# Start-up of a two-stream retention kernel: who normalises the first tile, and when weights and biases of later stages are prepared

**Profiler page.** How to read it: one execution, slowest core, us unless ns; L and a number is a source line. 1 busy time by engine, 2 the same in 40 slices (tenths; PEclk the granted TensorE clock), 3 DMA queues, 4 the chain that set the end, 5 groups by cost and what they waited for, 6 DMA issues and landing times.

```text
span 750.7 us, 31101 instructions
## 1 busy us (share of the span) xinstructions
PE 719.2 (96%) x12992; PEld 606.3 (81%) x12992; DVE 607.8 (81%) x2229; ACT 501.0 (67%) x947; POOL 328.1 (44%) x390
## 2 busy tenths in 40 slices
PE   4799999999999999999999999999999999999974
PEld 3777788888888888888888888888888888888863
DVE  4677778888888888888888888888888888888767
ACT  3576577677766577776767767666777667777620
POOL 6422225255363535425462462635345264634532
PEclk9799999999999999999999999999999999999996
DMA  5010000001010100101000010101001010010000
GB/s 171 3 30 2 3 3 3 3 2 31 2 31 3 31 3 3 30 3 30 3 27 7 3 30 3 32 3 30 4 2 31 3 30 3 6 28 2 17 16 28
DMA packets 19483, 13.06 MB, mean 17 GB/s; under 512 B 784, under 2 KB 18576, under 8 KB 19344
## 3 DMA queue, kind: packets, MB, share of 16 engines
q1 hardware_dynamic: 17616, 9.49, 4.4%
q10 hardware_dynamic: 1728, 1.59, 0.7%
HBM read 6.88 MB, written 4.19 MB: 15 GB/s over the span
## 4 chain that ended last, share of the span: by engine, by line
PE 93%; DVE 3%; issue 1%; DMA 1%; ACT 0%; POOL 0%; POOLq 0%; DVEq 0%; ACTq 0%
PE R L459 18%; PE F L500 16%; PE F L488 6%; PE F L319 5%; PE RET L488 5%; PE F L311 5%; PE R L311 5%; PE F L315 4%; PE F L312 4%; PE R L315 4%; PE R L312 4%; PE F L512 3%; PE RET L474 2%; PE F L474 2%; PE R L512 2%; PE RET L319 2%
## 5 line engine op out<-in xcount | busy, mean ns | idle before, releaser
L1159 POOL TENSOR_TENSOR rs<-vv,power 128x4 f32<-128x4 f32 (+1 forms) x144 | 127.5, 885 | 352.7 <-DVE vv L793 331.0
L1022 DVE TENSOR_TENSOR S<-R,con 128x256 f32<-128x256 f32 (+1 forms) x224 | 127.0, 570 | 53.1 <-PE R L459 46.9
L459 PEld LDWEIGHTS R<-qd,kx 32*128 32x128 f32 x4096 | 127.5, 188 | 34.0 <-DVE S L1022 14.2
L459 PE MATMUL R<-qd,kx 32*128 32x128 f32 (+3 forms) x4096 | 141.6, 275 | 5.9 <-DVE S L1022 3.9
L685 ACT ACTIVATE S<-R 128x384 f32<-128x384 f32 x192 | 91.3, 491 | 65.0 <-PE R L459 60.2
L500 PE MATMUL F<-w,hid 128*128 128x128 f32 x992 | 119.0, 278 | 0.0
L500 PEld LDWEIGHTS F<-w,hid 128*128 128x128 f32 x992 | 113.1, 192 | 1.3
L1155 POOL TENSOR_TENSOR X<-X,row 128x512 f32<-128x512 f32 x64 | 82.0, 1282 | 35.8 <-DVE Z L787 23.0
L709 ACT ACTIVATE hid<-F,f1bias 128x512 f32<-128x512 f32 x128 | 84.4, 686 | 4.8 <-PE F L315 2.7
L591 ACT ACTIVATE z_h<-F 128x512 fp32r<-128x512 f32 x64 | 38.3, 598 | 73.6 <-PE F L319 73.6
L696 ACT COPY vx<-vb 32x512 f32<-32x512 f32 x128 | 78.3, 612 | 1.1
(11 more groups left out here) (118 smaller groups left out, 1399.0 us busy)
## 6 DMA issues: line engine op xcount, KB each, us to landing
xin<-x_dram SPq DMA_DIRECT2D x16, 256.0 KB, 3.9
out_dram<-OUT SPq DMA_DIRECT2D x15, 256.0 KB, 2.5
w<-ffn_w_dram ACTq DMA_DIRECT2D x2, 512.0 KB, 7.3
wp<-proj_w_dram ACTq DMA_DIRECT2D x1, 512.0 KB, 4.7
row<-rows_dram SPq DMA_DIRECT2D x1, 512.0 KB, 9.4
con<-consts_dram SPq DMA_DIRECT2D x1, 370.0 KB, 5.2
out_dram<-OUT SPq DMA_DIRECT2D x2, 128.0 KB, 1.8
wo_in<-reto_w_dram SPq DMA_DIRECT2D x1, 128.0 KB, 6.3
```

The costliest lines, as they stand in the source:

```text
L459: mm = nc.tensor.matmul(window(R[g][:, 0:S_TILE], c), kx[quad(g), t * CHUNKS + c, :, :], queries, start=True, stop=True, skip_group_check= ...
L1022: nc.vector.tensor_tensor(S[t][:, banks, 0:n], RB[:, banks, 0:n], causal, ALU.mult).then_inc(masked, 1)
L1159: nc.gpsimd.tensor_tensor(dst, src, power[:, 0:dst.shape[1]], ALU.pow).then_inc(done, 1)
```

**Old kernel.**

| what | value |
|---|---|
| median of 3 runs | 753.57 us (753.28 to 754.2) |
| profiled execution | 752.49 us, span 750.7 us |
| PE busy | 719.2 us, 96% |
| PEld busy | 606.3 us, 81% |
| DVE busy | 607.8 us, 81% |
| ACT busy | 501.0 us, 67% |
| POOL busy | 328.1 us, 44% |

**Computes.**

```python
def _forward(x, ...):
    for i in range(N_LAYERS):
        ln_x = layer_norm(x, ln1_g[i], ln1_b[i])
        q, k, v, xo = split(ln_x @ proj_w[i] + proj_b[i], 4)   # q, k, v by head
        scores = einsum('bhld,bhmd->bhlm', q, k) * D[None]     # D: gamma ** (l - m) for l >= m, else 0
        ret = einsum('bhlm,bhmd->bhld', scores, v)
        ret = ret * silu(xo)
        x = x + ret @ reto_w[i] + reto_b[i]
        h = layer_norm(x, ln2_g[i], ln2_b[i])
        x = x + gelu(h @ ffn1_w[i] + ffn1_b[i], approximate=False) @ ffn2_w[i] + ffn2_b[i]
    return layer_norm(x, lnf_g, lnf_b)

x = x + _forward(_layernorm(x), ...)
w = (weights >= 0.0) * 2.0 - 1.0
x = x + clip((_layernorm(x) @ w.T) * scale + bias, -100, 100)
```

**Change tried.** VectorE writes the first tile's Z1 instead of ScalarE, with the mean and the root. The projection weights are loaded one layer per transfer. VectorE's other weights (reto, sign) are made in the first turn before the second scores' masks, and the split of the FFN weight of layer 0 and the other biases after those masks; TensorE's bias products stand after the second scores instead of before the first. GpSimd splits the projection weight of layer 1 at the end of the first turn, makes the input copies at the end of the second and splits the FFN weight of layer 1 at the end of the third, each after that turn's gates. The waits for these follow.

```diff
--- before.py
+++ after.py
@@ -203,11 +203,11 @@
 
         ident = con[:, C_ID:C_ID + P]
         FIRST_PARAMS_IN = 16 * 3
-        PARAMS_IN = 16 * 5
+        PARAMS_IN = 16 * 6
 
 
         PREP_W, PREP_B, PREP_ALL = 1, 2, 9
-        PREP_POOL = 2 * 3
+        PREP_WP1, PREP_W11 = 3, 2 * 3
         IDENTITY = ACT.Identity
         V_DONE, K_DONE, XO_DONE = 2, 3, 4
 
@@ -330,6 +330,8 @@
             def project_high(r, n):
 
                 if n == 0:
+                    if (r.i, r.c) == (0, STREAMS):
+                        pe.wait_ge(prep_pool, PREP_WP1)
                     pe.wait_ge(z1_hok, r.count(1, 1))
                     if r.past():
                         pe.wait_ge(masked, r.count(MASKS, 0))
@@ -401,6 +403,8 @@
                     w = [slice(n * P, (n + 1) * P) for n in range(HC)]
                     for n in parts:
                         if n == 0:
+                            if (f.i, f.c) == (0, STREAMS):
+                                pe.wait_ge(prep_pool, PREP_W11)
                             pe.wait_ge(z2_hok, f.count(1, 1))
                             pe.wait_ge(z1_lok, f.count(1, 2) if has_r else f.count(1, 1))
                             if has_r:
@@ -532,8 +536,6 @@
                     last_product(tail)
                 if has_r:
                     by_token()
-                if has_r and not has_f:
-                    other_biases()
                 if has_f:
                     ffn1([0, 1])
                 if has_r:
@@ -551,12 +553,14 @@
                 if tail is not None and has_r:
                     last_product(tail)
                 if has_r and not has_f:
-                    pe.wait_ge(prep, PREP_ALL)
-                    pe.wait_ge(prep_pool, PREP_POOL)
+                    other_biases()
                 if has_r:
                     scores(2)
                     earlier_tiles(0)
                     earlier_tiles(1)
+                if has_r and not has_f:
+                    pe.wait_ge(prep, PREP_ALL)
+                if has_r:
                     earlier_tiles(2)
                     retention(0)
                     retention(1)
@@ -731,8 +735,6 @@
                 if has_f:
                     gelu(2)
                     gelu(3)
-                if has_r and not has_f:
-                    act.wait_ge(prep, PREP_ALL)
                 if has_r:
                     copy_scores(1, 0)
                     copy_scores(1, 1)
@@ -741,15 +743,18 @@
                     copy_scores(2, 0)
                     copy_scores(2, 1)
                     tanh()
+                if has_r and not has_f:
+                    act.wait_ge(prep, PREP_ALL)
+                if has_r:
                     if not r.final:
                         first_normalise(r.after(1))
                         z1_high(r.after(1))
 
-            act.dma_start(wp[:, :, :], proj_w.rearrange("l p n -> p l n")).then_inc(first_params, 16)
+            act.dma_start(wp[:, 0, :], proj_w[0]).then_inc(first_params, 16)
             act.dma_start(col[:, :], columns).then_inc(first_params, 16)
             act.dma_start(w1[:, :, :], ffn1_w.rearrange("l p n -> p l n")).then_inc(params, 16)
+            act.dma_start(wp[:, 1, :], proj_w[1]).then_inc(params, 16)
             act.dma_start(w2[:, :, :, :], ffn2_w.rearrange("l (c p) n -> p l c n", p=P)).then_inc(params, 16)
-            first_normalise(Turn(0, 0))
             z1_high(Turn(0, 0))
             act.wait_ge(prep, PREP_B)
             act.wait_ge(zeroed, 2)
@@ -1068,12 +1073,12 @@
                 if has_r:
                     keys(0)
                     keys(1)
-                if has_r and not has_f:
-                    other_biases()
                 if has_r:
                     mask_diagonal(0, 0)
                     values_by_block()
                     mask_diagonal(0, 1)
+                if has_r and not has_f:
+                    other_weights()
                 if fin is not None:
                     final_norm(fin)
                 if lst is not None:
@@ -1081,6 +1086,9 @@
                 if has_r:
                     mask_diagonal(1, 0)
                     mask_diagonal(1, 1)
+                if has_r and not has_f:
+                    split_weights(w1, COL_G2, w1_g, w1_h, w1_l, 2)
+                    other_biases()
                 if fin is not None:
                     final_normalise(fin)
                 from_input = has_r and not r.final and r.after(1).layer == 0
@@ -1116,8 +1124,6 @@
                         low_part(r.after(1), z1_l, F[1], z1_h, z1_hok, z1_lok)
                     pair_shifted(r, 0)
 
-            first_norm(Turn(0, 0))
-
             def split_weights(w, gain, w_g, w_h, w_l, before):
 
                 nc.vector.tensor_scalar(w_g[:, 0, :], w[:, 0, :], col[:, gain:gain + 1], None,
@@ -1128,22 +1134,25 @@
                 nc.vector.tensor_tensor(w_l[:, 0, :], w_g[:, 0, :], w_h[:, 0, :].bitcast(F32),
                                         ALU.subtract).then_inc(prep, 1)
 
+            def other_weights():
+                dve.wait_ge(params, PARAMS_IN)
+                nc.vector.tensor_scalar(wo[:, :, :], wo_in[:, :, :], 0.5, None, ALU.mult).then_inc(prep, 1)
+
+                nc.vector.tensor_scalar(ws_ge[:, :], ws_in[:, :], 0.0, 2.0, ALU.is_ge, ALU.mult).then_inc(prep, 1)
+                dve.wait_ge(prep, 4)
+                nc.vector.tensor_scalar(ws_pm[:, :], ws_ge[:, :], -1.0, None, ALU.add).then_inc(prep, 1)
+                dve.wait_ge(prep, 5)
+                nc.vector.tensor_tensor(ws[:, :], ws_pm[:, :], row[:, ROW_SC, :], ALU.mult).then_inc(prep, 1)
+
+            first_norm(Turn(0, 0))
             dve.wait_ge(first_params, FIRST_PARAMS_IN)
             split_weights(wp, COL_G1, wp_g, wp_h, wp_l, 0)
+            dve.wait_ge(rs1_ok, 1)
+            normalise(Z1, xin[0], mv1, rs1[:, 0, :]).then_inc(z1_ok, 1)
             dve.wait_ge(prep_pe, 1)
             nc.vector.tensor_tensor(pbias[:, 0:OUTS], F[0][:, 0:OUTS], col[:, COL_PB:COL_PB + OUTS],
                                     ALU.add).then_inc(prep, 1)
             low_part(Turn(0, 0), z1_l, F[1], z1_h, z1_hok, z1_lok)
-
-            dve.wait_ge(params, PARAMS_IN)
-            nc.vector.tensor_scalar(wo[:, :, :], wo_in[:, :, :], 0.5, None, ALU.mult).then_inc(prep, 1)
-
-            nc.vector.tensor_scalar(ws_ge[:, :], ws_in[:, :], 0.0, 2.0, ALU.is_ge, ALU.mult).then_inc(prep, 1)
-            dve.wait_ge(prep, 4)
-            nc.vector.tensor_scalar(ws_pm[:, :], ws_ge[:, :], -1.0, None, ALU.add).then_inc(prep, 1)
-            dve.wait_ge(prep, 5)
-            nc.vector.tensor_tensor(ws[:, :], ws_pm[:, :], row[:, ROW_SC, :], ALU.mult).then_inc(prep, 1)
-            split_weights(w1, COL_G2, w1_g, w1_h, w1_l, 2)
             dve.wait_ge(zeroed, 2)
             run(dve, play)
             ending()
@@ -1192,6 +1201,15 @@
                 else:
                     pool.wait_ge(z1_ok, r.count(1, 1))
                 add_row(X[r.stream], X[r.stream], ROW_RB + r.layer).then_inc(xb1, 1)
+
+            def split_weights(w, gain, w_g, w_h, w_l, before):
+                nc.gpsimd.tensor_scalar(w_g[:, 1, :], w[:, 1, :], col[:, gain + 1:gain + 2], None,
+                                        ALU.mult).then_inc(prep_pool, 1)
+                pool.wait_ge(prep_pool, before + 1)
+                nc.gpsimd.tensor_copy(w_h[:, 1, :], w_g[:, 1, :]).then_inc(prep_pool, 1)
+                pool.wait_ge(prep_pool, before + 2)
+                nc.gpsimd.tensor_tensor(w_l[:, 1, :], w_g[:, 1, :], w_h[:, 1, :].bitcast(F32),
+                                        ALU.subtract).then_inc(prep_pool, 1)
 
             def play(s, has_r, has_f, fin, lst, tail):
                 r, f = s.after(1), s
@@ -1235,10 +1253,21 @@
                     inverse_root(rs4[:, :], vv4[:, :], ln4, fin.group(4, 4), rs4_ok)
                 if lst is not None:
                     inverse_root(rs4[:, :], vv4[:, :], ln4, lst.group(4, 4), rs4_ok)
+                if has_r and not has_f:
+                    pool.wait_ge(params, PARAMS_IN)
                 if has_r and fin is None:
                     first_bias(r)
                 if has_r and not r.final:
                     first_root(r.after(1))
+                if s.i == 0 and s.c < STREAMS:
+                    pool.wait_ge(gate_ok, r.count(1, 1))
+                    if s.c < 0:
+                        split_weights(wp, COL_G1, wp_g, wp_h, wp_l, 0)
+                    elif s.c == 0:
+                        for st in range(STREAMS):
+                            input_copy(Turn(0, st))
+                    else:
+                        split_weights(w1, COL_G2, w1_g, w1_h, w1_l, 3)
                 if has_r and fin is not None:
                     pool.wait_ge(gate_ok, r.count(1, 1))
                     first_bias(r)
@@ -1256,17 +1285,6 @@
 
                 nc.gpsimd.memset(OUT[s][:, :, :], 0.0).then_inc(stored[s], 16)
 
-            pool.wait_ge(params, PARAMS_IN)
```

(10 more changed lines are left out.)

**Outcome.** Change in run time: -0.35%.

The median went from 754.16 us (753.28 to 754.66, 7 runs) to 751.23 us (750.57 to 751.87, 7 runs): ratio 0.9965, 95% interval 0.9955 to 0.9975, or -2.9 us by the medians (-2.6 us by the ratio, with its interval -1.9 to -3.4).

What follows compares the result with a forecast made beforehand. Only the start-up could change, TensorE being busy nearly all the time from about 40 us, and a shorter start-up is kept whole. The sum -0.7 - 3.6 + 1.0 - 0.2 = -3.5 us gave 750.1 us, range 748.3 to 751.7.

Steps and rivals of the forecast that it cites:

- The first transposes come 0.6 us earlier, the smaller load adds 0.2 us: First tile: VectorE needs two times 0.60 us against ScalarE's 1.65; transposes about 0.6 us earlier, smaller first load maybe 0.2.
- Keys, kx copies and bias products leave the path to the scores, second scores 4.3 us sooner: Start-up, first scores: all three leave the path; second scores at about 21 us instead of 25.17, roughly 4.3 us sooner.
- About 1 us comes back: Between second and third scores: 2.9 us of bias products, VectorE's FFN weight split and wait for biases return about 1 us.
- The half clock stays, perhaps shorter, 0.4 us gained: Around 25 to 30 us: granted clock of 0.50 probably stays, perhaps shorter; 0.4 us estimated for the shorter stretch.
- GpSimd's moved work costs 0.2 us: Behind the gates of three turns: GpSimd's work beside VectorE operations mostly reading PSUM, in gaps over 5 us, counted 0.2 us.
- The way to slower that was named: GpSimd's late work delays second norm's roots, slows VectorE's copies in two turns: +5.4 - 3.5, about 755.5 us; slower 0.04.

**Why the prediction held, and which of its steps did not.**

The main cause of the -2.9 us: the path to the second scores got 4.3 us shorter (they start at 20.86 us instead of 25.17), since the input comes sooner, VectorE makes the keys before the other weights instead of after them, and its five kx copies no longer run beside GpSimd's weight work (1.39 instead of 4.91 us). But 2.4 us of that were given back before the third scores (26.50 instead of 28.39), because TensorE's 24 bias products now stand alone between them, for the most part at half clock. With only idle gaps of the changed kernel filled with throwaway operations, which held the clock up for 3 us more, it took 748.89 us instead of 751.23 us (ratio to the kernel before 0.9924 instead of 0.9965); with 23 of the 24 products left out it took 749.13 us (0.9926).

The table has, beside the kernel before: the kernel with only the first tile's normalisation on VectorE and one layer of projection weights per load; with only the preparation of later weights and biases moved; with the whole change; and with the whole change and 15 throwaway operations in TensorE's idle gaps.

| start, us | before | first tile, loads alone | moved work alone | the change | change, gaps filled |
|---|---|---|---|---|---|
| input there, statistics | 5.65 | 5.12 | 5.92 | 4.60 | 4.80 |
| first transposes | 10.57 | 9.34 | 10.84 | 8.81 | 9.01 |
| second scores | 25.17 | 24.86 | 21.96 | 20.86 | 20.84 |
| third scores | 28.39 | 28.08 | 28.56 | 26.50 | 24.63 |
| fourth scores | 33.37 | 33.02 | 33.52 | 32.08 | 29.27 |
| first gates of the next turn | 56.13 | 55.35 | 56.27 | 54.73 | 51.61 |
| ratio to the kernel before | 1 | 0.9981 | 1.0005 | 0.9965 | 0.9924 |

- **"The first transposes come 0.6 us earlier, the smaller load adds 0.2 us": too small.** The normalisation was sized right: from the first statistics to the transposes it is 4.21 us instead of 4.92, 0.7 us less. The load was not. In the four traces with one layer per load the statistics start at 4.60, 4.80, 4.84 and 5.12 us, in the four with one large load at 5.65, 5.86, 5.89 and 5.92 us: means of 4.84 and 5.83 us, so 1.0 us.
- **"Keys, kx copies and bias products leave the path to the scores, second scores 4.3 us sooner": right in the sum.** Forecast for keys, first and second scores were 15.5, 18 and 21 us; they started at 15.00, 18.29 and 20.86. The parts were less right: 1.76 us of the 4.31 stood already at the first transposes, against 0.7 forecast, and 2.55 us came behind them, against 3.6. Nor were the bias products on the path to the second scores: in the kernel before they held up only the first ones. They end there at 21.5 us, while VectorE is busy with the kx copies until 23.7 us, and the second scores wait for the masks behind these. The kx copies took 1.39 us where GpSimd was idle and 4.91 us where it prepared weights and input copies. The Trainium skill, "SBUF — State Buffer", section "SBUF: two separate sides", says that a VectorE operation in a two-port mode and a GpSimd operation exclude each other from a shared pair of ports for a whole instruction. No run here shows the mode of these copies, but the five of the kernel before agree: their median is 1.35 us and the shortest 0.34 us, and GpSimd's instructions beside them took 0.6 to 1.3 us each.
- **"About 1 us comes back": the step that failed.** 2.4 us came back by the third scores and 2.9 us by the next turn, whose gates start 1.40 us earlier. The sum took the products at 2.9 us, as they ran before at full clock, and counted about 1 us of that as exposed. They span 4.62 us in the changed kernel. From the second scores to the third it is 3.22 us in the kernel before, 5.64 us in the changed one and 3.79 us in the changed one with its gaps filled: 1.85 of the 2.42 us that came back go with the half clock, and 0.57 us stay with the clock up. In the kernel before the products had cost little, because VectorE still made the key copies meanwhile.
- **"The half clock stays, perhaps shorter, 0.4 us gained": wrong in sign.** It stayed as long as before, at 0.50 from about 22.5 to 32.7 us in both traces. But where TensorE had waited 3.9 of 10 us in it, it was now busy all 10. Work drawn forward into a slow stretch is slower work. The Trainium skill, "TensorE: Matmul & The Clock Gate", section "What's actually happening", says that the throttled state is the default and activity releases it; that filling idle gaps kept the clock at 0.99 up to 25.8 us agrees. The kernel before with its gaps filled does not: TensorE was busy there without a gap from 18.53 us, and the clock still fell, at 21.3 us, and was 0.50 from 22 to 28 us. There the measurement decides, and what made it fall stays open.
- **The credit was given to the wrong part.** The forecast put 0.7 us to the first tile and its load, 3.6 us to the moved work, and took 0.8 us off for what comes back and the rest. Alone, the moved work gave 754.79 us against 754.35 us, nothing; the first tile and its load gave -1.45 us. Together they gave -2.9 us, more than the sum (by the ratios -0.35% against -0.19% and +0.05%; at the next turn's gates -1.40 us against -0.78 and +0.14), since each takes the other's obstacle away: with VectorE's preparation still ahead of the keys a start 1.2 us earlier reaches them as 0.3 us, while with the preparation moved, a start 2.03 us earlier (10.84 to 8.81) reaches the third scores as 2.06 us.
- **"GpSimd's moved work costs 0.2 us": it cost nothing that shows.** Over the three turns in which it runs the lead stays at 1.40, 1.39 and 1.44 us. It ran beside VectorE operations that read PSUM: the mask of 1280 columns took 1.49 us beside GpSimd's split (at 33.57 us in the changed kernel) and with GpSimd idle (at 34.53 us in the kernel before). The way to slower that was named didn't happen.

So -3.5 us was forecast and -2.9 us measured, and that they lie so close is in part luck. The errors offset each other: 1 us too little at the load, 1 us too much for the path from there to the second scores, and about 2 us too little for what comes back. Nor was the lead of the start-up simply kept, as forecast: in the traces it is 1.40 us after the first turn and 2.00 us at the last gates ahead of 700 us, and why it grows is not shown. The profiled executions differ by only 1.0 us in the end, because that of the kernel before alone ran at full clock from 715 to 732 us; the seven other traces have 0.80 to 0.90 there and need 1.0 to 1.5 us more from the last gates to the end. With such an end the execution of before would have taken 753.5 to 754.0 us, by this estimate, 2.0 to 2.5 us more than that of the changed kernel.

**What to carry to other kernels.**

Before small work is moved off a path, look what it was hidden behind: the bias products ran in time that TensorE had to wait for VectorE anyway, and moved behind the scores nothing hid them. A lead gained ahead of a stretch at the lower clock is worth less than the trace before suggests, as the waits in it turn into slow work; read the granted clock of the stretch into which the work moves. Two changes at the start of a chain should be timed together as well as alone, and the load that starts it deserves a size of its own.

**What the runs showed of the hardware that was not expected.**

Throwaway products in TensorE's idle gaps made a kernel faster: 15 operations in the changed kernel, 0.9924 against 0.9965, and 18 in the kernel with only the preparation moved, 0.9965 against 1.0005. The kernel before, whose gaps 23 of them filled, got 0.9987, and its clock was at half from 21.3 to 28.1 us.

The granted clock did not tell all. At the start it reads 1.00, yet the products of 128x512 started 0.42 us apart (0.43 us from 14.68 to 15.11 us in the changed kernel), and later 0.23 us apart, in the kernel before from 15.59 us on. The products of one column show the same: eight of them took 1.87 us at 5.67 us in the changed kernel, as they did at a granted clock of 0.50 with only the preparation moved (at 23.35 us), and 1.05 us at full clock with the gaps filled (at 21.86 us). So TensorE ran the first 14 us at the pace of the lower level, whatever the profile's clock reads there, and an earlier start meets more of it: from the first transposes to the keys it is 6.19 us in the changed kernel (8.81 to 15.00), where all nine products ahead of the keys kept that pace, and 5.70 us with only the preparation moved (10.84 to 16.54), where the last ones started 0.23 us apart. The timeline of the changed kernel, early and in the next turn:

```profile
14.68 0.63 PE L311 MATMUL R<-z_h,wp_h 128*128 128x512 f32 x1
15.11 0.63 PE L312 MATMUL R<-z_h,wp_l 128*128 128x512 f32 x1
...
39.07 0.40 PE L311 MATMUL R<-z_h,wp_h 128*128 128x512 f32 x1
39.30 0.40 PE L312 MATMUL R<-z_h,wp_l 128*128 128x512 f32 x1
```

In the kernel before, the changed one and the one with only the preparation moved the clock fell at 22.4 to 22.6 us, though TensorE had done different things just before: in the first it had been busy without a gap since 18.29 us, in the third it had waited for 1.47 us up to 21.96 us. With only the first tile and its load changed it fell at 22.0 us, with 23 bias products left out at 22.8 us.

The same work at the end of these kernels did not get the same clock: from 715 to 732 us the eight traces of this case read 1.00 (one), 0.90 (five) and 0.80 (two), and the stretch from the last gates ahead of 700 us to the end took 56.4, 57.4 to 57.5 and 57.9 us. So a difference of 1 us between two single executions says little about the kernels.
